# The first routing of a mixture-of-experts kernel takes the instruction order of the second

## The chip, the cores and the metric

One core of a Trainium2 chip runs the whole program. The metric is the device time of one execution in microseconds (us). Before the change it is 1435.56 us, the median of three executions (1433.5 to 1439.75).

The core has five engines, each with its own in-order queue of instructions: PE multiplies matrices, DVE works elementwise and reduces, ACT evaluates functions and copies, POOL (GpSimd) issues indirect transfers here, SP issues plain transfers. They meet through semaphores: an instruction may wait until a counter has reached a value, and all that is queued behind it on its engine waits too.

## The reference, cut to what matters

Sixteen sequences of 256 tokens of width 256 go through a half-weighted feed-forward layer, attention, and the same feed-forward layer again:

```python
x = x + 0.5 * ffn(layernorm(x), ...)
x = x + attn(layernorm(x), ...)
x = x + 0.5 * ffn(layernorm(x), ...)
```

`ffn` sends each token to 4 of 64 experts (the 4 highest of `logits + router_bias`, with normalised softmax scores as weights) and adds a shared expert of hidden size 512, through which every token goes.

## The kernel before, in words

The 4096 tokens are 32 tiles of 128, in 8 groups of 4 tiles (`NG = 8`, `GT = 4`). The program is a sequence of blocks: first routing, first experts, attention, second routing, second experts, combination. At the end of a block all engines meet. The change is in the first routing block, the function `route_and_shared` with `first_layer` true; the second routing is the same function with `late` true.

For each group g the block does this:

- **normalise** (DVE): the layer norm of four tiles, into `xn`. In the first layer its means come from `moments(i)` (DVE, eight tiles at a time) and its inverse root from `root(i)` (POOL).
- **flip_x**, then **logits_of** (PE): `xn` is transposed into `p_t`, ACT copies it into `xnT` (`keep_xnT`), PE multiplies it with the router's weights, ACT copies the logits (`keep_logits`).
- **choose** (DVE): the four experts of each token, as the one-hot planes `hot` and their sum `mask`.
- **count** (PE) with **open_tiles** (DVE), **base** (PE) with **place_tiles** (DVE), **planes** (PE): how many tokens each expert gets, which tiles of the sorted array they open, and where each lands. `planes` writes its results into `p_t[0]`, which `flip_x` of the next group overwrites; `flip_x(g + 1, 0)` therefore waits for `planes_read`, which the fourth instruction of `take_rows(g)` raises.
- **take_rows** (DVE): the row numbers of the sorted array. When they are there (`rows_ready`), POOL issues 16 indirect scatters (line 255), which write the group's tokens to `sorted_x`.
- **advance** (DVE): counters for the next group.
- **take_logits**, **shift_group** (DVE), **tangents** (ACT), **share_group** (DVE): the four weights of each token. In the first layer they travel with the token, so POOL waits for `shared_out` too. In the second layer `share_group` and `tangents` are not there, and the weights are made at the end.
- the shared expert: four times **up** (PE, two banks of `p_g` and `p_u` in turn), **silu** (ACT), **gate** (DVE), then two times **down** (PE, a single bank `p_d`) and **add_shared** (DVE). `up(g, c)` waits for the gate two steps before it, `down(g, h)` for the group's last gate and for the add before it.

The first block also clears `sorted_x`: 48 fills by SP in three parts. POOL waits for part 0 ahead of group 0, part 1 ahead of group 1 and part 2 ahead of group 4. `root(2)` stands on POOL's queue between the scatters of groups 1 and 2, `root(3)` between those of 3 and 4. POOL's last step in the block is to wait until all scatters have landed.

The order is written out by hand, per engine. In the first layer before, group g runs choose, up 0, count, up 1, base, up 2, planes, up 3, and then the transposes and logits of group g + 1. Group 6 and group 7 are different: up 3 of group 6 comes after the logits of group 7, and group 7 has a list of its own. In the second layer group g + 1 is chosen, counted and placed between the steps of group g's shared expert.

Of the kernel before, what the change touches and what calls it, by code (L numbers as in the profile page):

```python
# [25 lines left out]
NG = NT // GT  # L26
# [70 lines left out]
def route_and_shared(nc, mem, io, st, layer):  # L97
# [5 lines left out]
    with m.stack:  # L103
# [156 lines left out]
        def _(v):  # L260
# [172 lines left out]
            if first_layer:  # L433
# [5 lines left out]
                for g in range(NG - 1):  # L439
                    gate(g, 0)  # L440
                    if g:
                        add_shared(g - 1, 0)
                    normalise(g + 1)
                    open_tiles(g)
                    gate(g, 1)
                    take_logits(g)
                    shift_group(g)
                    if g:
                        add_shared(g - 1, 1)
                    place_tiles(g)  # L450
                    if g in (2, 4):
                        moments(g // 2 + 1)
                    gate(g, 2)
                    share_group(g)
                    take_rows(g)
                    if g < NG - 2:
                        gate(g, 3)
                    advance(g)
                    choose(g + 1)
                g = NG - 1  # L460
                gate(g - 1, 3)
                gate(g, 0)
                open_tiles(g)
                take_logits(g)
                shift_group(g)
                gate(g, 1)
                share_group(g)
                place_tiles(g)
                add_shared(g - 1, 0)
                take_rows(g)  # L470
                add_shared(g - 1, 1)
                advance(g)
                gate(g, 2)
                gate(g, 3)
# [38 lines left out]
        def _(act):  # L513
# [31 lines left out]
            for g in range(NG):  # L545
                silu(g, 0)
                if late and g + 1 < NG:
# [3 lines left out]
                if first_layer and g == NG - 1:  # L551
                    tangents(g)
                silu(g, 1)
                if first_layer and g < NG - 1:
                    tangents(g)
                silu(g, 2)
                if first_layer and g < NG - 2:
                    silu(g, 3)
                if first_layer and g < NG - 1:
                    keep_xnT(g + 1, 0)  # L560
                    keep_xnT(g + 1, 1)
                    keep_logits(g + 1)
                if late or g >= NG - 2:
                    silu(g, 3)
# [4 lines left out]
        def _(pe):  # L569
# [79 lines left out]
            if first_layer:  # L649
                for g in range(NG - 1):  # L650
                    up(g, 0)
                    if g:
                        down(g - 1, 0)
                    count(g)
                    up(g, 1)
                    if g:
                        down(g - 1, 1)
                    base(g)
                    up(g, 2)
                    planes(g)  # L660
                    if g < NG - 2:
                        up(g, 3)
                    flip_x(g + 1, 0)
                    flip_x(g + 1, 1)
                    logits_of(g + 1)
                g = NG - 1
                up(g - 1, 3)
                up(g, 0)
                count(g)
                up(g, 1)  # L670
                base(g)
                down(g - 1, 0)
                planes(g)
                down(g - 1, 1)
                up(g, 2)
                up(g, 3)
            else:
                up(0, 0)
                count(0)
                base(0)  # L680
                planes(0)
                for g in range(NG):
                    if g:
                        up(g, 0)
                    if g + 1 < NG:
# [1220 lines left out]
```

## Time and profile before

| | |
|---|---|
| median of three executions | 1435.56 us |
| the profiled execution | 1432.81 us, span 1431.0 us |
| mean granted clock of PE | 0.958 of 2.4 GHz |
| busy shares of the span | PE 87%, DVE 65%, POOL 61%, ACT 49% |

The span starts with the first routing. PE does its first transposes at 17.55 us, and its first transposes for the experts' block at 260.75 us. The second routing runs from 929.97 to 1153.58 us by the same two marks. "PE" rows are groups of matmuls in a row; a bracket at the end of a row tells how long the engine had been idle before it, and what released it. PEld are weight loads, which overlap matmuls.

### The profile page before, as it was taken

To read this page: it belongs to the slowest core of one execution; us is meant where nothing else is said; L and a number is where in the kernel's file an instruction comes from. 1 tells how busy PE (TensorE), PEld (TensorE's weight loads), DVE (VectorE), ACT (ScalarE), POOL (GpSimd) and SP (SyncE) were. 2 spreads that over 40 slices of the span, in tenths; PEclk is the share of its full clock that TensorE was granted. 3 is DMA by queue.
4 is the path that set the end of the run, shared out by engine and by line. 5 is a ranking of instruction groups with operands and counts; after the bars stand their busy time and mean duration, and the time that the engine had idled before them with its cause. 6 is when DMAs were issued, how large, how long until landed. Compare 5 with 4: busy or idle time off the path is not lost. (4 is left out here: it accounts for less than half of the span.)

```text
span 1431.0 us, 27528 instructions
## 1 busy us (share of the span) xinstructions
PE 1244.9 (87%) x7586; PEld 800.6 (56%) x7587; DVE 935.9 (65%) x3185; ACT 695.0 (49%) x1359; POOL 869.6 (61%) x950
## 2 busy tenths in 40 slices
PE   4999988699989757999999999689999989988882
PEld 2555555577767524454555554346656567666661
DVE  4887875345544458989898988367767443346665
ACT  1111110356656438888888888411111155555551
POOL 1466566444677538788778851036666647777773
PEclk9999989799999969999999999879999999999996
DMA  9993223689999803333232310033233378899997
GB/s 366 395 402 142 96 94 112 203 271 298 286 292 302 249 21 44 49 41 48 40 47 41 45 21 1 15 143 116 88 120 109 109 220 272 260 292 356 377 357 261
DMA packets 123973, 250.53 MB, mean 175 GB/s; under 512 B 23168, under 2 KB 72960, under 8 KB 122496
## 3 DMA queue, kind: packets, MB, share of 16 engines
q0 software_dynamic: 55296, 127.71, 30.3%
q1 hardware_dynamic: 61088, 104.89, 21.9%
q10 hardware_dynamic: 7520, 17.14, 3.5%
q8 instruction: 27, 0.44, 0.1%
q14 instruction: 42, 0.34, 0.1%
HBM read 134.58 MB, written 115.08 MB: 174 GB/s over the span
## 5 line engine op out<-in xcount | busy, mean ns | idle before, releaser
L255 POOL DMA_INDIRECT sorted_x<-r_xn,rows x256 | 261.3, 1021 | 190.4 <-DVE rows L355 104.5
L844 POOL DMA_INDIRECT results<-e_y,e_dest x192 | 187.7, 977 | 75.5 <-issue 45.9
L882 PE MATMUL e_p_u<-up,e_xT 128*128 x1536 | 208.9, 280 | 7.5 <-ACT e_hT L938 6.8
L882 PEld LDWEIGHTS e_p_u<-up,e_xT 128*128 128x128 f32 x1536 | 190.1, 195 | 12.7 <-issue 12.1
L1329 POOL DMA_INDIRECT x_res<-results,rows x104 | 166.4, 1600 | 25.8 <-issue 24.0
L1366 DVE TENSOR_REDUCE a_mx<-a_p_s 128x2 f32<-128x512 f32 x256 | 169.8, 681 | 16.4 <-PE a_p_s L1627 16.3
L945 ACT ACTIVATE e_y<-e_p_y 128x512 f32<-128x512 f32 x192 | 114.6, 598 | 130.0 <-DMA results<-e_y,e_dest 72.5
L874 PE MATMUL e_p_x<-ident,e_xt 128*128 128x128 f32 x768 | 128.0, 290 | 49.9 <-DMA e_xt<-sorted_x 45.7
L530 ACT ACTIVATE r_hT<-r_p_g 128x512 f32<-128x512 f32 x64 | 38.2, 597 | 264.7 <-PE r_p_u L576 264.7
L1528 ACT ACTIVATE a_prob<-a_p_e 128x512 f32<-128x512 f32 x256 | 146.7, 605 | 18.5 <-PE a_p_e L1638 16.9
L874 PEld LDWEIGHTS e_p_x<-ident,e_xt 128*128 128x128 f32 x768 | 82.4, 143 | 115.6 <-DMA e_xt<-sorted_x 67.2
L927 ACT ACTIVATE e_xT<-e_p_x 128x512 f32<-128x512 f32 x192 | 114.4, 596 | 61.0 <-PE e_p_x L874 57.8
L897 PE MATMUL e_p_y<-e_dn,e_hT 64*128 64x256 f32 x768 | 134.9, 429 | 0.0
L576 PE MATMUL r_p_g<-up,sup 128*128 128x512 f32 x256 | 132.6, 642 | 0.0
L576 PE MATMUL r_p_u<-up,sup 128*128 128x512 f32 x256 | 121.2, 596 | 0.0
L586 PE MATMUL r_p_d<-sdown,r_hT 128*128 128x256 f32 x512 | 116.3, 380 | 4.5 <-DVE r_hT L272 2.8
L586 PEld LDWEIGHTS r_p_d<-sdown,r_hT 128*128 128x128 f32 x512 | 96.3, 190 | 27.8 <-issue 11.8
L826 POOL DMA_DIRECT2D results<-e_y x96 | 64.1, 668 | 74.1 <-ACT e_y L945 61.1
L1627 PE MATMUL a_p_s<-a_qkT 128*128 128x256 bf16 x512 | 98.8, 276 | 5.8 <-DVE a_mx L1366 5.6
L1638 PE MATMUL a_p_e<-a_qkT 128*128 128x512 bf16 x256 | 97.6, 382 | 6.2 <-ACT a_qkT L1569 3.3
L1003 DVE COPY e_hT<-e_p_u 128x128 f32<-128x128 f32 x96 | 28.0, 292 | 108.8 <-PE e_p_u L889 108.8
L272 DVE TENSOR_TENSOR r_hT<-r_hT,r_p_u 128x512 f32<-128x512 f32 x64 | 43.8, 684 | 81.1 <-ACT r_hT L530 81.1
(195 smaller groups left out, 2240.5 us busy)
## 6 DMA issues: line engine op xcount, KB each, us to landing
sorted_x<-r_scratch SPq DMA_DIRECT2D x48, 528.0 KB, 16.4
e_xt<-sorted_x POOLq DMA_DIRECT2D x96, 264.0 KB, 4.7
e_xt<-sorted_x SPq DMA_DIRECT2D x96, 264.0 KB
e_dn<-in_dn SPq DMA_DIRECT2D x384, 64.0 KB
results<-e_y POOLq DMA_DIRECT2D x96, 256.0 KB, 4.0
yk<-results ACTq DMA_DIRECT2D x28, 512.0 KB, 5.9
up<-in_up SPq DMA_DIRECT2D x2, 4096.0 KB, 21.2
up<-in_up SPq DMA_DIRECT2D x8, 1024.0 KB, 5.3
```

Source lines behind the costliest of these rows:

```text
L255: pool.indirect_dma_start(io.sorted_x[:, :], bass.IndirectOffsetOnAxis(ap=st.rows[:, k, t:t + 1], axis=0), xn[:, t, :], None).then_inc(sca ...
L576: last = nc.tensor.matmul(dst[c % 2][:, :], st.sup[:, kc, w, c * P:(c + 1) * P], xnT[:, g * GW + kc * GT * P:g * GW + (kc + 1) * GT * P], ...
L586: last = nc.tensor.matmul(p_d[:, (j % 2) * D:(j % 2 + 1) * D], hT[g % 2][:, c, j * P:(j + 1) * P], st.sdown[:, c, :], start=(c == 0), stop ...
L844: pool.indirect_dma_start(io.results[:, :], bass.IndirectOffsetOnAxis(ap=dest[:, i:i + 1], axis=0), y[p % 4][:, j, :], None).then_inc(y_ou ...
L874: last = nc.tensor.transpose(p_x[b][:, j, c, :], xt[q][:, j, c * P:(c + 1) * P], st.ident[:, :])
L882: last = nc.tensor.matmul(p_u[b][:, j * P:(j + 1) * P], xT[b][:, j, c, :], st.up[:, ds(at[j] + c * 2 * F, 2 * F)], start=(c == 0), stop=(c ...
L897: last = nc.tensor.matmul(p_y[b][:, j, 0:D], hT[q][j * F:(j + 1) * F, :], dn[q][j * F:(j + 1) * F, :], start=True, stop=True)
L927: nc.scalar.activation(xT[b][:, :, :, :], p_x[b][:, :, :, :], ACT.Copy).then_inc(xT_copied, 1)
L945: nc.scalar.activation(y[q][:, :, :], p_y[q % 2][:, :, 0:D], ACT.Copy).then_inc(y_ready, 1)
L1329: pool.indirect_dma_start(X[:, t * D:(t + 1) * D], None, io.results[0:NX * P, :], bass.IndirectOffsetOnAxis(ap=st.rows[:, k, t:t + 1], axi ...
L1366: nc.vector.tensor_reduce(mx[:, q, REP * u:REP * u + REP], p_s[k % 2][:, :].rearrange("p (r t) -> p r t", r=REP), AX.X, ALU.max).then_inc( ...
L1528: nc.scalar.activation(prob[k // TB][:, k % TB, :], p_e[k % 2][:, :], ACT.Exp, scale=float(HD) ** -0.5)\
```

## The change

The first layer loses its own order. On PE the branch of the second layer is used for both. On ACT the transposes and logits of group g + 1 are copied right behind `silu(g, 0)` in both layers, and `tangents(g + 1)` stands between `silu(g, 1)` and `silu(g, 2)`; `tangents(0)` comes behind `silu(0, 0)`. On DVE the first layer's loop follows the second layer's, with three differences from it: `take_logits` and `shift_group` of group g + 1 come behind `open_tiles(g + 1)`, `share_group(g + 1)` comes behind `place_tiles(g + 1)`, and `moments(2)` and `moments(3)` stand at the end of groups 1 and 3. POOL's and SP's programs are the same as before. No instruction is added or taken away.

```diff
@@ vector, first layer @@
                 choose(0)
-                for g in range(NG - 1):
+                open_tiles(0)
+                take_logits(0)
+                shift_group(0)
+                normalise(1)
+                place_tiles(0)
+                share_group(0)
+                for g in range(NG):
+                    if g:
+                        gate(g - 1, 3)
+                    take_rows(g)
                     gate(g, 0)
+                    advance(g)
+                    if g + 2 < NG:
+                        normalise(g + 2)
                     if g:
                         add_shared(g - 1, 0)
-                    normalise(g + 1)
-                    open_tiles(g)
+                    if g + 1 < NG:
+                        choose(g + 1)
                     gate(g, 1)
-                    take_logits(g)
-                    shift_group(g)
                     if g:
                         add_shared(g - 1, 1)
-                    place_tiles(g)
-                    if g in (2, 4):
-                        moments(g // 2 + 1)
+                    if g + 1 < NG:
+                        open_tiles(g + 1)
+                        take_logits(g + 1)
+                        shift_group(g + 1)
                     gate(g, 2)
-                    share_group(g)
-                    take_rows(g)
-                    if g < NG - 2:
-                        gate(g, 3)
-                    advance(g)
-                    choose(g + 1)
-                g = NG - 1
-                gate(g - 1, 3)
-                gate(g, 0)
-                open_tiles(g)
-                take_logits(g)
-                shift_group(g)
-                gate(g, 1)
-                share_group(g)
-                place_tiles(g)
-                add_shared(g - 1, 0)
-                take_rows(g)
-                add_shared(g - 1, 1)
-                advance(g)
-                gate(g, 2)
-                gate(g, 3)
+                    if g + 1 < NG:
+                        place_tiles(g + 1)
+                        share_group(g + 1)
+                    if g in (1, 3):
+                        moments(g // 2 + 2)
+                gate(NG - 1, 3)
@@ scalar, loop over g @@
                 silu(g, 0)
-                if late and g + 1 < NG:
+                if first_layer and g == 0:
+                    tangents(0)
+                if g + 1 < NG:
                     keep_xnT(g + 1, 0)
                     keep_xnT(g + 1, 1)
                     keep_logits(g + 1)
...
                 silu(g, 1)
-                if first_layer and g < NG - 1:
-                    tangents(g)
+                if first_layer and g + 1 < NG:
+                    tangents(g + 1)
                 silu(g, 2)
...
@@ tensor: the branch of the second layer, now for both @@
             logits_of(0)
-            if first_layer:
...
+            up(0, 0)
+            count(0)
+            base(0)
+            planes(0)
+            for g in range(NG):
+                if g:
                     up(g, 0)
...
+                if g + 1 < NG:
                     flip_x(g + 1, 0)
                     flip_x(g + 1, 1)
+                if g:
+                    down(g - 1, 0)
+                if g + 1 < NG:
                     logits_of(g + 1)
...
                 up(g, 1)
+                if g:
+                    down(g - 1, 1)
+                if g + 1 < NG:
+                    count(g + 1)
                 up(g, 2)
+                if g + 1 < NG:
+                    base(g + 1)
                 up(g, 3)
...
+                if g + 1 < NG:
+                    planes(g + 1)
```

## Rows read from the trace of the kernel before

**Rows 1.** Stretches: us, busy of PE, PEld, DVE, ACT, POOL, granted clock, DMA.

```profile
202.70:212.40 9.70, 8.96 (x29) 6.52 (x30) 7.14 (x33) 1.58 (x3) 4.31 (x5) 0.50 0.16 54
...
946.00:956.50 10.50, 9.64 (x29) 6.74 (x30) 10.05 (x32) 1.58 (x3) 5.32 (x5) 0.51 0.11 39
...
968.14:1119.11 150.97, 150.81 (x613) 93.24 (x613) 110.86 (x357) 22.50 (x42) 102.27 (x97) 1.00 0.31 108
45.91:179.82 133.91, 127.66 (x512) 77.44 (x512) 108.44 (x376) 20.38 (x40) 83.29 (x82) 1.00 0.65 250
```

**Rows 2.** Waits of PE, first routing: us in total, times, longest us.

```profile
PE r_p_t L597 <- DVE r_scratch L343: 6.9, 7, 3.9
PE r_p_r L608 <- ACT up L522: 5.8, 8, 0.7
```

**Rows 3.** PE in order of time (start, us): how the first routing ends.

```profile
243.03 3.69 PE L586 MATMUL r_p_d<-sdown,r_hT 128*128 128x256 f32 x16 [0.69 <-DVE x_res L277]
260.75 2.15 PE L874 MATMUL e_p_x<-ident,e_xt 128*128 128x128 f32 x8 [14.03 <-DMA e_xt<-sorted_x]
```

**Rows 4.** POOL in order of time: three rows first routing, one second.

```profile
72.89 0.96 POOL L255 DMA_INDIRECT sorted_x<-r_xn,rows  x1 [5.12 <-DVE rows L355]
...
93.10 1.69 POOL L235 TENSOR_TENSOR rstd<-r_scratch 128x8 f32<-128x8 f32 x1
...
254.24 0.96 POOL L255 DMA_INDIRECT sorted_x<-r_xn,rows  x1 [0.30 <-issue]
...
1147.42 0.97 POOL L255 DMA_INDIRECT sorted_x<-r_xn,rows  x1 [0.30 <-issue]
```

**Rows 5.** PE in order of time: first routing's opening, then the second routing.

```profile
29.46 0.29 PE L616 MATMUL r_p_r<-ones_b,r_scratch 128*64 128x1 bf16 x4
...
941.35 0.28 PE L616 MATMUL r_p_r<-ones_b,r_scratch 128*64 128x1 bf16 x4
...
946.17 1.85 PE L597 MATMUL r_p_t<-ident,r_xn 128*128 128x128 f32 x8 [1.97 <-DVE r_scratch L343]
...
959.70 0.29 PE L616 MATMUL r_p_r<-ones_b,r_scratch 128*64 128x1 bf16 x4 [1.71 <-DVE r_scratch L320]
...
996.86 1.04 PE L597 MATMUL r_p_t<-ident,r_xn 128*128 128x128 f32 x8
...
1146.02 3.69 PE L586 MATMUL r_p_d<-sdown,r_hT 128*128 128x256 f32 x16 [0.69 <-DVE x_res L277]
```

**Rows 6.** DVE in order of time, first routing: group 0, then moments(2).

```profile
34.65 1.22 DVE L378 TENSOR_TENSOR r_scratch<-r_scratch 128x1024 f32<-128x1024 bf16 x1
...
37.46 0.14 DVE L333 TENSOR_TENSOR r_scratch<-r_p_r,r_scratch 64x1 f32<-64x1 f32 x1
...
38.91 0.17 DVE L393 TENSOR_SCALAR r_scratch<-r_scratch 128x16 f32<-128x16 f32 x1
...
40.34 0.42 DVE L340 TENSOR_SCALAR r_scratch<-r_p_t 128x256 f32<-128x256 f32 x1
...
88.34 2.69 DVE L283 BATCH_NORM_STATS2 r_scratch<-x_res 128x6 f32<-128x256 f32 x8
...
91.98 0.68 DVE L272 TENSOR_TENSOR r_hT<-r_hT,r_p_u 128x512 f32<-128x512 f32 x1
```

**Rows 7.** DVE in order of time, second routing: groups 1 and 2.

```profile
955.21 0.42 DVE L299 TENSOR_TENSOR r_scratch<-r_scratch,bias 128x256 f32<-128x256 f32 x1
...
993.24 0.69 DVE L272 TENSOR_TENSOR r_hT<-r_hT,r_p_u 128x512 f32<-128x512 f32 x1 [2.78 <-ACT r_hT L530]
...
995.21 0.42 DVE L343 TENSOR_TENSOR r_scratch<-r_scratch,r_p_t 128x256 f32<-128x256 f32 x1
...
1001.14 1.41 DVE L293 TENSOR_SCALAR r_xn<-x_res,mean,rstd 128x256 f32<-128x256 f32 x4
```

**Rows 8.** ACT in order of time, second routing: the logits of group 1.

```profile
952.41 0.38 ACT L526 ACTIVATE r_scratch<-r_p_r 128x256 f32<-128x256 f32 x1 [3.76 <-PE r_p_r L608]
```

**Rows 9.** All scatters of line 255: ns min/median/max, first and last start.

```profile
L255 POOL DMA_INDIRECT sorted_x<-r_xn,rows x256: 956/969/2126, 46.5 to 1147.4; - x128
```

More of the change, by code:

```diff
@@ L550, in _ @@
                     keep_logits(g + 1)
-                if first_layer and g == NG - 1:
-                    tangents(g)
                 silu(g, 1)
-                if first_layer and g < NG - 1:
-                    tangents(g)
+                if first_layer and g + 1 < NG:
+                    tangents(g + 1)
                 silu(g, 2)
[L557 to L564, printed above, removed]
+                silu(g, 3)
             if late:
@@ L648, in _ @@
             logits_of(0)
-            if first_layer:
-                for g in range(NG - 1):
-                    up(g, 0)
[L652 to L662, printed above, removed]
+            up(0, 0)
[4 more added lines that the diff above has]
+                if g:
+                    up(g, 0)
+                if g + 1 < NG:
                     flip_x(g + 1, 0)
                     flip_x(g + 1, 1)
+                if g:
+                    down(g - 1, 0)
+                if g + 1 < NG:
                     logits_of(g + 1)
[L666 to L669, printed above, removed]
                 up(g, 1)
[L671 to L674, printed above, removed]
+                if g:
+                    down(g - 1, 1)
+                if g + 1 < NG:
+                    count(g + 1)
                 up(g, 2)
+                if g + 1 < NG:
+                    base(g + 1)
                 up(g, 3)
[L677 to L685, printed above, removed]
-                        flip_x(g + 1, 0)
-                        flip_x(g + 1, 1)
-                    if g:
-                        down(g - 1, 0)
-                    if g + 1 < NG:
-                        logits_of(g + 1)
-                    up(g, 1)
-                    if g:
-                        down(g - 1, 1)
-                    if g + 1 < NG:
-                        count(g + 1)
-                    up(g, 2)
-                    if g + 1 < NG:
-                        base(g + 1)
-                    up(g, 3)
-                    if g + 1 < NG:
-                        planes(g + 1)
+                if g + 1 < NG:
+                    planes(g + 1)
             down(NG - 1, 0)
```

## The prediction, made blind

> **What bounds the kernel now.** I read the waits of PE in the first routing first, then PE and POOL in order of time at that block's end, and then the second routing, because the change gives the first routing the order that the second already has: its rows are the nearest price of the new order.
>
> In the first routing PE is the busy engine, but it stops twice per group. It waits for the fourth step of `take_rows` before the next group's transposes, 6.9 us in seven waits, and for ACT's copy of `xnT` before the logits, 5.8 us in eight [rows 2]. The longest, 3.9 us, is ahead of group 7, where no `up` is left to cover it, and behind it PE ran at a granted clock of 0.50, which is 1.2 GHz, for nearly 10 us [rows 1, 2]. Five groups took 133.91 us, so 26.78 each; the second routing did six in 150.97 us, 25.16 each, with PE busy for 150.81 of them [rows 1].
>
> The block's end is not PE's. PE's last matmul ended at 243.03 + 3.69 = 246.72, but the experts' first transposes came at 260.75, after 14.03 us of idle PE [rows 3]. In between POOL issued the scatters of group 7, the last ending at 254.24 + 0.96 = 255.20 [rows 4]. The next block's loads start behind that. So two things are to be had: PE's stops, and the late scatters of the last group.
>
> **The change, part by part.** I follow the new first routing through marks whose distances are rows.
>
> Opening, a loss. `count(0)` starts at 29.46 as before [rows 5]: all ahead of it is unchanged. In the second routing the transposes of group 1 come 946.17 - 941.35 = 4.82 us behind `count(0)` [rows 5]. The new first routing has more on DVE in that stretch: `take_logits` with `shift_group`, 37.46 - 34.65 = 2.81 us, and `share_group`, 40.34 - 38.91 = 1.43 us [rows 6]. Both stand ahead of `take_rows(0)`, whose fourth step frees `p_t[0]`. `share_group(0)` waits for the Tanh on ACT; `normalise(1)` and `place_tiles(0)` lie between it and `shift_group(0)`, so I cost that wait at nothing. It would hold `take_rows(0)`, and through it PE and POOL. The transposes of group 1 then start at 29.46 + 4.82 + 2.81 + 1.43 = 38.52.
>
> PE will have been idle for most of that stretch. The second routing's rows already hold what this does: behind the same stop it ran 10.5 us at 0.51 [rows 1]. From its transposes at 946.17 to `up(1, 0)` at 968.14 it took 21.97 us [rows 1, 5]. Of this 1.71 us is `count(1)` waiting for `choose(1)` [rows 5], which started at 955.21 behind `take_logits` although the logits were copied at 952.41 + 0.38 = 952.79 [rows 7, 8]. In the new first routing `take_logits` stands behind `choose`, which can start 2.42 us sooner, so this wait goes. `up(1, 0)` starts at 38.52 + 21.97 - 1.71 = 58.78. Before, it started at 45.91, the left edge of the stretch in [rows 1], though without group 1's counting done: the opening costs 12.9 us.
>
> Groups 1 to 6. The second routing's six took 150.97 us [rows 1]. The transposes lie behind `up(g, 0)` and the copies to `xnT` behind `down(g - 1, 0)`, so both stops go. Three things are added to that order. First, `share_group`, 1.43 us, falls into DVE's idle 2.78 us ahead of `gate(g, 3)` [rows 6, 7]. Second, `tangents(g + 1)` waits on ACT for `shift_group`, ahead of `silu(g, 2)`; behind it are `gate(g, 2)`, `place_tiles(g + 1)` and `up(g + 1, 0)`. No row shows that wait. From the order of the steps I estimate some 0.4 us of delay on DVE, so 2.78 - 1.43 - 0.4 = 0.95 us of idle time remain; for PE I bound it between nothing and 1 us a group and take nothing. Third, `moments`, 91.98 - 88.34 = 3.64 us [rows 6], is now ahead of `gate(g, 3)` in groups 1 and 3. It exceeds the idle time by 2.69, and the transposes have a margin: `p_t[0]` is free at 995.21 + 0.42 = 995.63, and they start at 996.86, 1.23 us later [rows 5, 7]. So PE stops for 2.69 - 1.23 = 1.46 us, twice: 2.92. The ends are nothing (if the margin is larger) and 2.69 each.
>
> POOL. `rows_ready` of group 1 comes sooner than before, when it released POOL at 72.89 [rows 4], but POOL must also have the second part of the fills. These had landed by then; how much earlier no row shows. At worst the scatters begin again at 72.89 and `root(2)`, queued behind them, ends where it did, at 93.10 + 1.69 = 94.79 [rows 4]. `normalise(4)` waits for it with all of DVE's next steps behind it. It comes 1001.14 - 993.24 = 7.90 us after `gate(g - 1, 3)` [rows 7], at about 58.78 + 25.16 + 2.69 + 7.90 = 94.5. So that wait is between nothing and 0.3 us, ahead of work with slack; I take nothing. A group's 16 scatters take 93.10 - 72.89 = 20.2 us [rows 4], under the 25.16 of a group, so POOL catches up.
>
> End of the block. `up(7, 0)` starts at 58.78 + 150.97 + 2.92 = 212.67. In the second routing POOL's last scatter ended at 1147.42 + 0.97 = 1148.39, 29.28 us after its `up(7, 0)` at 1119.11 [rows 1, 4]: 241.95 here. From the last scatter's end to the experts' first transposes the first routing took 260.75 - 255.20 = 5.55 us [rows 3, 4]. That gives 247.50. PE's last matmul, at 1146.02 + 3.69 in the second routing [rows 5], 30.60 us after `up(7, 0)`, would end at 243.27, inside that time. The experts thus start at 247.50 instead of 260.75, **13.25 us earlier**. What follows is unchanged and hangs on no earlier transfer that I could find, so the whole of it passes to the end. After a shorter stop the experts' opening may regain the high clock sooner; I put that at nothing.
>
> As a check by pieces: the opening loses 12.9 us, five groups give back 5 x (26.78 - 25.16) = 8.1, `moments` costs 2.9, and from group 6 on the old order needed 260.75 - 179.82 = 80.93 us where the new needs 25.16 + 29.28 + 5.55 = 59.99, 20.9 back. The sum is 13.2.
>
> Against the profiled execution, 1432.81 us, that is 1419.6; against the median, 2.75 us higher, 1422.3. I take 1421.
>
> **The rivals.**
>
> A: the new order does as well as the second routing in full, because the added DVE steps hide: without 2.81, 1.43 and 2.92 the gain is 20.4 us, 1414 by the middle of the two references. For it speaks that DVE has idle time; against it that the opening is a chain in which DVE comes last.
>
> B: the opening holds the low clock for all of group 0. It regained the high clock after some 10.5 us in the second routing [rows 1]; here the rest up to 58.78, some 9.8 us, would take twice as long. The gain falls to 3.5 us, 1431: no difference that can be told.
>
> C: POOL stays the last. With DVE denser beside the scatters each could take longer. The trace's median is 969 ns and its longest 2126 [rows 9]; if the last 16 were all of the longest kind, they would end 16 x 1.16 = 18.5 us later, and the time would be 1439, 5 us above before; more if earlier groups stretch too. Against it: the second routing ran the same order and its scatters count in the same median. The Trainium skill, page SBUF — State Buffer, section "Who interferes with whom", has a rule that would lead there: VectorE in a two-port mode holds the ports that it shares with GpSimd for the whole instruction, and GpSimd cannot write descriptors meanwhile. By that rule the scatters should stretch; the trace agrees for single scatters at most.
>
> D, slower: DVE becomes the bound of each group. Place: ahead of `gate(g, 3)` and `take_rows(g + 1)`, for which the transposes of the next group wait in groups 1 to 6. It decides once the stops exceed the 13.25 us gained, that is 2.2 us in each of six groups, for which DVE has to come 2.2 + 1.23 + 0.95 = 4.4 us later than I count; slower by 7 us needs 1.2 us more. At 7 us it costs 6 x 4.8 = 28.9 us, so 1450. Against it: the work counted is taken from rows, and what is added to the second routing's order is only `share_group`, 1.43, the small steps of `shift_group`, and the wait for the Tanh.
>
> **How the numbers follow.** Forecast 0.70, A 0.08, B 0.11, C 0.05, D 0.06. The forecast's own ends: with `moments` in full (2.5 more), the wait on ACT at 1 us a group (6 more) and the median as reference the time is 1431; with no stop at `moments` and the profiled execution as reference 1417. The range is 1414 to 1431: it takes these in, B's time and most of A. A change under 0.5%, some 7 us, cannot be told from none here. Faster than that has forecast and A, 0.78; within it B and 0.03 of C, 0.14; slower 0.08.
>
> **What the profile would show.** Right: transposes of group 1 near 38.5 us with a clock of 0.5 behind them, `up(1, 0)` near 58.8, groups of 25.2 us with two stops of 1.5 us ahead of the transposes of groups 3 and 5, no wait for the copies of `xnT`, the last scatter ending near 242 and the experts' transposes near 247.5. Wrong: stops in every group (D, or ACT's wait), `count(1)` still waiting, scatters longer than 969 ns (C), the high clock returning only near 59 (B), or an experts' block longer than before.

## The result and the profile after

The changed kernel takes 1420.03 us (median of six executions, 1419.38 to 1423.83) against 1433.81 us (1431.26 to 1439.75) for the kernel before: a ratio of 0.990 with a 95% interval of 0.9881 to 0.9919, or 13.8 us. The forecast was 1421 us, 13.25 us less than the middle of its two references, in a range of 1414 to 1431.

| | before | after |
|---|---|---|
| span of the profiled execution, us | 1431.0 | 1417.8 |
| experts' first transposes (end of the first routing), us | 260.75 | 246.50 |
| from there to the attention's first matmul, us | 244.18 | 241.07 |
| attention, us | 425.04 | 424.76 |
| second routing, us | 223.61 | 223.57 |
| second experts and combination, us | 277.42 | 281.90 |

The first routing lost 14.25 us. The two stretches that hold an experts' block moved by -3.11 and +4.48 us, though the change doesn't touch their instructions, and the span fell by 13.2 in all. I call the start of the experts' first transposes **the mark** below; it tells small effects in the first routing apart better than the whole time does.

PE in order of time in the kernel after (start, duration in us, then the row as in the groups above):

```profile
28.92 0.29 PE L605 MATMUL r_p_r<-ones_b,r_scratch 128*64 128x1 bf16 x4
...
37.51 1.94 PE L586 MATMUL r_p_t<-ident,r_xn 128*128 128x128 f32 x8 [2.82 <-DVE r_scratch L343]
...
57.60 1.98 PE L565 MATMUL r_p_g<-up,sup 128*128 128x512 f32 x4
...
87.77 1.06 PE L586 MATMUL r_p_t<-ident,r_xn 128*128 128x128 f32 x8 [1.39 <-DVE r_scratch L343]
...
139.51 1.06 PE L586 MATMUL r_p_t<-ident,r_xn 128*128 128x128 f32 x8 [1.39 <-DVE r_scratch L343]
...
211.22 1.98 PE L565 MATMUL r_p_g<-up,sup 128*128 128x512 f32 x4
...
238.14 3.69 PE L575 MATMUL r_p_d<-sdown,r_hT 128*128 128x256 f32 x16 [0.69 <-DVE x_res L277]
246.50 2.11 PE L834 MATMUL e_p_x<-ident,e_xt 128*128 128x128 f32 x8 [4.67 <-DMA e_xt<-sorted_x]
```

These are the prediction's marks: `count(0)`, the transposes of group 1, `up(1, 0)`, the transposes of groups 3 and 5 with the only stops ahead of transposes after the opening, `up(7, 0)`, and the end. Where [rows 3] had 14.03 us of idle PE ahead of the experts, 4.67 us are left.

Stretches of the kernel after (us, busy of PE, PEld, DVE, ACT, POOL, granted clock, DMA share, GB/s):

```profile
34.00:37.50 3.50, 0.39 (x1) 0.13 (x2) 3.14 (x13) 0.00 (x0) 0.00 (x0) 0.50 1.03 416
37.50:47.40 9.90, 9.21 (x29) 6.75 (x30) 9.48 (x39) 1.58 (x3) 4.10 (x4) 0.50 1.06 381
47.40:57.60 10.20, 10.20 (x34) 4.33 (x33) 7.56 (x25) 1.90 (x4) 7.76 (x9) 0.99 1.03 395
57.60:211.22 153.62, 150.84 (x613) 93.08 (x612) 128.11 (x441) 23.34 (x48) 104.53 (x101) 1.00 0.57 214
```

In the opening PE stood nearly idle and then ran 9.9 us at a granted clock of 0.50. The six groups from `up(1, 0)` to `up(7, 0)` took 153.62 us, of which PE was idle for 2.78, the two stops of 1.39. The low stretch that stood ahead of the last group [rows 1] is gone.

Waits of PE in the first routing (us in total, times, longest):

```profile
PE r_p_t L586 <- DVE r_scratch L343: 5.6, 3, 2.8
...
PE r_p_r L625 <- DVE r_scratch L334: 3.4, 1, 3.4
...
PE r_p_r L597 <- ACT up L518: 1.4, 2, 0.7
```

The wait for the copies of `xnT` went from eight times, 5.8 us [rows 2], to two, those of groups 0 and 1. The 6.9 us ahead of the transposes became 5.6, half of it in the opening.

POOL in order of time, then the one DVE row that waits for it:

```profile
71.19 1.11 POOL L255 DMA_INDIRECT sorted_x<-r_xn,rows  x1 [7.92 <-DMA sorted_x<-r_scratch]
...
92.27 1.67 POOL L235 TENSOR_TENSOR rstd<-r_scratch 128x8 f32<-128x8 f32 x1
...
217.80 0.96 POOL L255 DMA_INDIRECT sorted_x<-r_xn,rows  x1 [4.18 <-DVE rows L355]
222.04 0.97 POOL L255 DMA_INDIRECT sorted_x<-r_xn,rows  x1 [3.28 <-issue]
...
239.76 0.96 POOL L255 DMA_INDIRECT sorted_x<-r_xn,rows  x1 [0.30 <-issue]
243.39 2.24 POOL L782 DMA_DIRECT2D e_xt<-sorted_x  x4 [2.67 <-POOLq L103]
```

```profile
94.08 1.51 DVE L293 TENSOR_SCALAR r_xn<-x_res,mean,rstd 128x256 f32<-128x256 f32 x4 [1.03 <-POOL rstd L235]
```

Group 1's scatters now wait for the second part of the fills, not for DVE as in [rows 4], and `normalise(4)` waits 1.03 us for `root(2)` behind them. POOL's last scatter ends at 240.72, PE's last matmul at 238.14 + 3.69 = 241.83.

### The profile page after: what moved, and what is told of

Same layout as the page of the kernel before. It is cut to its first block and busy times, and to the rows that moved or that the text cites. A ratio compares the mean times of both kernels' runs of the same rounds, so it can differ in the third digit from the quotient of the medians.

```text
span 1417.8 us, 27522 instructions
## 1 busy us (share of the span) xinstructions
PE 1243.9 (88%) x7586; PEld 802.2 (57%) x7587; DVE 936.1 (66%) x3185; ACT 696.8 (49%) x1359; POOL 872.8 (62%) x950
## 5 line engine op out<-in xcount | busy, mean ns | idle before, releaser
L255 POOL DMA_INDIRECT sorted_x<-r_xn,rows x256 | 264.3, 1032 | 172.6 <-issue 80.3
L1488 ACT ACTIVATE a_prob<-a_p_e 128x512 f32<-128x512 f32 x256 | 146.7, 605 | 18.5 <-PE a_p_e L1598 16.9
L956 DVE TENSOR_TENSOR e_h<-e_sg,e_p_u 128x128 f32<-128x128 f32 x96 | 27.5, 286 | 103.0 <-ACT e_sg L892 98.6
```

Of the source, the lines that this page charges most:

```text
L255: pool.indirect_dma_start(io.sorted_x[:, :], bass.IndirectOffsetOnAxis(ap=st.rows[:, k, t:t + 1], axis=0), xn[:, t, :], None).then_inc(sca ...
L1488: nc.scalar.activation(prob[k // TB][:, k % TB, :], p_e[k % 2][:, :], ACT.Exp, scale=float(HD) ** -0.5)\
```

## The experiments

Every kernel below is the changed one with the edit named. Gains are against the kernel before: at the mark from the profiled execution (before: 260.75), in time from the medians of one comparison.

| kernel | mark, us | gain at the mark | gain in time | ratio, 95% interval |
|---|---|---|---|---|
| changed kernel | 246.50 | 14.25 | 13.78 | 0.9881 to 0.9919 |
| e7_after, unaltered | 246.38 | 14.37 | 12.74 | 0.9888 to 0.9942 |
| e12_after, unaltered | 247.91 | 12.84 | 17.94 | 0.9846 to 0.9915 |
| e1_split | 244.86 | 15.89 | 14.10 | 0.9873 to 0.9925 |
| e2_fill | 249.38 | 11.37 | 9.86 | 0.9894 to 0.9949 |
| e3_pad3 | 269.19 | -8.44 | -8.06 | 1.0014 to 1.0071 |
| e4_tail | 253.60 | 7.15 | 9.87 | 0.9892 to 0.9950 |
| e5_early | 246.09 | 14.66 | 16.01 | 0.9863 to 0.9917 |
| e9_open | 244.66 | 16.09 | 18.91 | 0.9847 to 0.9918 |
| e10_cover | 255.46 | 5.29 | 8.31 | 0.9928 to 0.9984 |
| e11_root | 240.92 | 19.83 | 20.92 | 0.9820 to 0.9883 |
| e6_pad1, one execution | 253.45 | 7.30 | 1.15 | none |
| e8_short, one execution | 247.07 | 13.68 | 9.52 | none |

What is gained at the mark arrives at the end: over the eleven kernels with several executions the gain in time is 1.0 us more than that at the mark on average, 5.1 apart at most. The prediction's "what follows is unchanged" holds to that accuracy. For e6 and e8 only the marks are used below.

> The changed kernel once more, unaltered, for a second trace of it. The first routing should repeat its marks within 1 us: transposes of group 1 at 37.5, the two stops of 1.39 us, the experts' first transposes at 246.5. The time behind the first routing should differ by some us from the first trace, if the experts' blocks vary on their own (they took 241 and 282 us in that trace against 244 and 277 before); if they do not vary, these numbers repeat within 0.5 us.

> The changed kernel unaltered, on the chip of the rearranged one, as its reference: experts' first transposes at 246.4 to 246.5 us as in both executions seen so far, the time 1420 to 1421. Should the two times lie within 3 us of each other although the first marks differ by 7, the experts' block gives back what the routing gains.

The repeats give the changed kernel's own spread: three medians of 1420.03, 1420.85 and 1415.90 us, marks of 246.50, 246.38 and 247.91. In e12 the 3 us bound that I had set for "the experts' block gives back what the routing gains" was met by a hair (e11 below: 1412.92 against 1415.90, marks 7 us apart); with a spread of 5 us between repeats that decides nothing, and the table speaks against it.

### What ends the block: POOL's scatters or PE

In the changed kernel the last four scatters of group 7 are left out, which frees POOL four scatters sooner and changes nothing on PE or DVE.

```diff
+                    if first_layer and g == NG - 1 and k == K - 1:
+                        continue
...
-            pool.wait_ge(scattered, K * NT * 16)
+            pool.wait_ge(scattered, K * NT * 16 - (GT * 16 if first_layer else 0))
```

> The changed kernel without the last four of group 7's 16 scatters in the first routing (the fourth choice of its tokens is left out). POOL's last scatter then ends 5 us sooner, at 235.7. Theory: PE and DVE end the block at 242.6, and POOL's scatters are no longer the bound; the experts' first transposes move by less than 1 us from 246.5. Rival: POOL sets the end as in the forecast (last scatter's end plus 5.55 us), and the transposes come 4 to 5 us sooner, at 242.

PE, then POOL, in order of time, without the four scatters:

```profile
238.67 3.69 PE L577 MATMUL r_p_d<-sdown,r_hT 128*128 128x256 f32 x16 [0.69 <-DVE x_res L279]
247.07 2.00 PE L836 MATMUL e_p_x<-ident,e_xt 128*128 128x128 f32 x8 [4.71 <-DMA e_xt<-sorted_x]
```

```profile
235.28 0.96 POOL L257 DMA_INDIRECT sorted_x<-r_xn,rows  x1 [0.30 <-issue]
243.92 2.25 POOL L784 DMA_DIRECT2D e_xt<-sorted_x  x4 [7.68 <-POOLq L103]
```

POOL was done at 236.24, 4.5 us sooner than in the changed kernel, and only waited longer for the other engines: 7.68 us instead of 2.67. The mark stayed 4.71 us behind PE's last matmul (4.67 in the changed kernel) while its distance from the last scatter went from 5.78 to 10.83. So PE, with the add behind its last matmul, ends the block now, not POOL. It is close: 240.72 + 5.55, POOL's way by the distance of [rows 3, 4], gives 246.27 against the 246.50 measured.

POOL's first load for the experts tells the same. In the kernel before it started 2.34 us behind the last scatter's end at 255.20:

```profile
257.54 2.24 POOL L822 DMA_DIRECT2D e_xt<-sorted_x  x4 [2.34 <-POOLq L103]
```

In the changed kernel it started 2.67 us behind the last scatter (243.39), without the four scatters 7.68, but 1.56 us behind PE's last matmul in both (243.39 - 241.83 and 243.92 - 242.36).

### The stops behind the moments

`moments` was cut in halves, one at the end of each of groups 0 to 3 (e1). Then one (e6) or three (e3) idle products of 1.25 us were put on DVE in each of groups 0 to 6, behind `share_group`; their result is not used.

```diff
# e1
-                    if g in (1, 3):
-                        moments(g // 2 + 2)
+                    if g < 4:
+                        half(g // 2 + 2, g % 2)
# e6: range(1), e3: range(3)
                         share_group(g + 1)
+                        for _ in range(3):
+                            link(nc.vector.tensor_tensor(pick, hot.rearrange("p (k t e) -> p k t e", k=K, e=E),
...
```

> The changed kernel with the means of groups 4 to 7 taken in halves: four tiles at the end of group 0 and four with the variance steps at the end of group 1, and the same in groups 2 and 3 (before: eight tiles at the end of groups 1 and 3). Theory: the two stops of PE ahead of the transposes, 1.39 us each in the changed kernel, come from DVE being late by more than its idle time (0.95) and the margin of the transposes (1.23), 2.2 us together; a half is 1.35 us or, with the variance steps, 2.3, so the stops fall to 0.1 or less, the experts' first transposes come 2.8 us sooner (243.7 instead of 246.5) and the time falls by 2.8 us, to 1417.2. Rival: the stops are covered later, since POOL or the block's end sets the pace: the stops go, but the experts' transposes stay within 0.5 us of 246.5.

> The changed kernel with one more elementwise step of 1.25 us on DVE behind share_group(g + 1) in groups 0 to 6. Theory: 1.25 lies inside the 2.2 us that DVE has to give, so the plain groups get no stop; the two stops behind moments grow to 2.6 us, and the rows of group 7 come 0.3 us later: the experts' first transposes at 249.3 us, up to 4.6 us later for each stop that also drops the clock. Rival: there is no margin, each us costs one: 255 us and stops in every group.

> The changed kernel with three more elementwise steps of 1.22 us (1024 columns, into a scratch tile that is written anew before its next use) on DVE behind share_group(g + 1), 3.75 us in each of groups 0 to 6. Theory: DVE has 2.2 us to give in a plain group before PE stops. So stops of 1.5 us ahead of the transposes of groups that had none, 1.39 + 3.75 = 5.1 us behind the two groups with moments, and rows of group 7 that are 2.8 us later: the experts' first transposes at 263 us instead of 246.5, the time near 1436. Rival 1: there is no margin and each us costs one: 7 x 3.75 = 26 us, the transposes at 273. Rival 2: DVE is hidden, under 3 us in all.

The transposes of groups 3 and 5, PE in order of time: first halved moments, then one product more, then three more, here with groups 4, 6 and 7 too.

```profile
87.49 1.06 PE L597 MATMUL r_p_t<-ident,r_xn 128*128 128x128 f32 x8
...
137.94 1.06 PE L597 MATMUL r_p_t<-ident,r_xn 128*128 128x128 f32 x8
```

```profile
90.28 1.94 PE L590 MATMUL r_p_t<-ident,r_xn 128*128 128x128 f32 x8 [2.65 <-DVE r_scratch L343]
...
144.81 1.94 PE L590 MATMUL r_p_t<-ident,r_xn 128*128 128x128 f32 x8 [2.58 <-DVE r_scratch L343]
```

```profile
95.00 1.94 PE L590 MATMUL r_p_t<-ident,r_xn 128*128 128x128 f32 x8 [5.09 <-DVE r_scratch L343]
...
123.22 1.07 PE L590 MATMUL r_p_t<-ident,r_xn 128*128 128x128 f32 x8 [1.57 <-DVE r_scratch L343]
...
153.60 1.94 PE L590 MATMUL r_p_t<-ident,r_xn 128*128 128x128 f32 x8 [5.12 <-DVE r_scratch L343]
...
183.21 1.06 PE L590 MATMUL r_p_t<-ident,r_xn 128*128 128x128 f32 x8 [1.56 <-DVE r_scratch L343]
...
209.83 1.06 PE L590 MATMUL r_p_t<-ident,r_xn 128*128 128x128 f32 x8 [1.35 <-DVE r_scratch L343]
```

With halves both stops are gone, and the way from the transposes of group 2 to the mark is 244.86 - 62.12 = 182.74 us instead of 246.50 - 61.14 = 185.36: 2.62 us, where 2.78 stood. The mark itself came only 1.64 us sooner, since that execution's opening was 1 us later. In the whole time 2.6 us don't show.

The products lengthen the stops by what they take, as the theory of a fixed margin has it: 1.39 + 1.25 gives 2.64, measured 2.65 and 2.58; with three, 1.39 + 3.75 gives 5.14, measured 5.09 and 5.12. The margin itself is shown too: in groups 4 and 6, which have no moments ahead of them, one product makes no stop and three make 1.57 and 1.56 us, so DVE had 3.75 - 1.57 = 2.18 us to give, just the 0.95 + 1.23 of the prediction. What I had left out is the clock. Behind stops of 1.39 us the transposes take 1.06 us (granted clock 1.00), behind these 1.94 (0.50, which is 1.2 GHz), and the group costs some 1.6 us on top (e6: 116.98 - 90.28 = 26.70 us to the next transposes, 25.11 in the changed kernel).

So rival D's mechanism works, and it is nearer than I wrote: three products, 3.75 us of DVE a group, made the kernel slower than before by 0.14 to 0.71%. Between e6 (7.3 us gained at the mark) and e3 (8.44 lost) the sign changes, by a straight line, near 2.4 us a group, a rough estimate from one execution each; I had put it at 4.4. D's sum gave every group the full margin, which the two with moments have used up, and no price to the clock.

### The cover over the copies of xnT

`down(g - 1, 0)` went back behind the logits, so that nothing lies between a group's transposes and its logits.

```diff
-                if g:
+                if g and late:
                     down(g - 1, 0)
                 if g + 1 < NG:
                     logits_of(g + 1)
+                if g and first_layer:
+                    down(g - 1, 0)
```

> One step of the change undone: in the first routing the down matmuls of the group before stand behind logits(g+1) again, so that TensorE has nothing between the transposes of a group and its logits while ScalarE and VectorE copy them out of PSUM. Theory (the down matmuls hide that copy): TensorE stops for about 0.74 us ahead of the logits of each of groups 2 to 7, 6 x 0.74 = 4.4 us, and the experts' first transposes move from 246.50 to about 250.9. Rival (the logits come earlier, choose(g+1) starts sooner, and the two stops behind the moments shrink by as much): the sum stays and the experts start at 246 to 248.

PE in order of time, groups 3 and 5:

```profile
88.34 1.06 PE L586 MATMUL r_p_t<-ident,r_xn 128*128 128x128 f32 x8 [1.39 <-DVE r_scratch L343]
90.14 3.06 PE L597 MATMUL r_p_r<-rw,up 128*128 128x64 f32 x16 [0.74 <-ACT up L518]
93.00 5.98 PE L575 MATMUL r_p_d<-sdown,r_hT 128*128 128x256 f32 x16
...
145.36 1.06 PE L586 MATMUL r_p_t<-ident,r_xn 128*128 128x128 f32 x8 [1.29 <-DVE r_scratch L343]
147.16 2.00 PE L597 MATMUL r_p_r<-rw,up 128*128 128x64 f32 x16 [0.74 <-ACT up L518]
```

The stops came back in every group (the wait for ACT: eight times, 6.0 us), 4.6 us more than with the cover, as the theory said; but the mark moved by 8.96. In group 3 the two short stops, 1.39 and 0.74 us close together, were followed by a drop of the clock (granted 0.61 from 93 to 99 us): logits 3.06 instead of 2.00, `down` 5.98 instead of 3.67, 3.4 us in one group. In group 5 nearly the same pair was not, and why the one and not the other is open. Another 1.0 to 1.5 us is spread over the groups and not accounted for.

### The opening

First another filling of PE: `up(0, 1)` ahead of the transposes of group 1.

```diff
             up(0, 0)
             count(0)
+            if first_layer:
+                up(0, 1)
             base(0)
             planes(0)
...
-                up(g, 1)
+                if g or late:
+                    up(g, 1)
```

> The changed kernel with up(0, 1) moved into the gap of the first layer's opening, between count(0) and base(0); nothing else moves. Theory: the opening is a chain through DVE (choose, open, weights, place, take_rows), and the low clock behind it is its second cost. The transposes of group 1 then start at 37.5 us as before, count(1) waits for choose(1), and up(1, 0) starts at 57.6 if the clock still falls, or 2.5 us sooner (55.1) if the filled gap keeps it high, as transposes and logits would then take 3.1 instead of 5.6 us. Rival: the opening is bound by the amount of PE work, so 3.7 us of it put into the gap bring up(1, 0) to 53.9 in either case.

PE in order of time:

```profile
37.88 1.71 PE L586 MATMUL r_p_t<-ident,r_xn 128*128 128x128 f32 x8 [2.92 <-DVE r_scratch L343]
40.28 3.68 PE L597 MATMUL r_p_r<-rw,up 128*128 128x64 f32 x16 [0.69 <-ACT up L518]
...
49.00 0.38 PE L605 MATMUL r_p_r<-ones_b,r_scratch 128*64 128x1 bf16 x4 [5.05 <-DVE r_scratch L320]
```

Neither number for `up(1, 0)` came: the mark is 2.9 us later. The transposes stood where they were, since they wait for DVE, and the work taken to fill that gap was missing at the next one, ahead of `count(1)`, which now waits 5.05 us for `choose(1)`. The opening is DVE's chain, and PE's filling can only be moved along it.

Then the change in parts: the old order for groups 0 to 5, group 6 as a change-over and the new order for group 7 (e4), or the old one for group 0, group 1 as the change-over and the new order behind it, with the moments halved and early (e5).

```diff
# tensor; e4: start = 7, e5: start = 2; the old order for the groups ahead
+            start = 6 + 1 if first_layer else 0
+            for g in range(start):
+                up(g, 0)
...
+                flip_x(g + 1, 1)
+                logits_of(g + 1)
...
-            for g in range(NG):
+            for g in range(start, NG):
```

> The order of before for groups 0 to 5 of the first routing; group 6 is a change-over in which group 7 is chosen, counted and placed ahead of group 7's shared expert; group 7 runs as in the changed kernel. So only the late order is changed, without the new opening and without the stops at moments. Theory: most of the gain lies here, since the old order spent 3.9 us of stop, 10 us at the low clock and then the late scatters of group 7 from group 6 on. Walked through with the rows of before, up(7, 0) starts near 209 us, group 7's rows are ready near 219, and the experts' first transposes come near 248.5 us instead of 260.75: 12 us less than before, about the changed kernel's time. Rival: the gain comes from the stops in all groups, about 1.6 us each; then this kernel has two groups' share and the stop ahead of group 7, 8 us, and the experts' transposes come near 252.5.

> Group 0 of the first routing in the order of before, group 1 as the change-over (group 2 is chosen, counted and placed ahead of group 2's shared expert), groups 2 to 7 in the new order; means of groups 4 to 7 in halves, and normalise(4) behind gate(2, 2), since root(2) stands behind the scatters of group 1. Theory: the new order's loss is its opening, where group 0 is counted with nothing beside it; the change-over needs 31.3 us from up(s, 0) to up(s + 1, 0), as it did at group 6 in the kernel with only the tail changed, so up(2, 0) comes at 45.9 + 31.3 = 77.2 instead of 82.8 us, the transposes of group 3 at 83.3 instead of 87.8, and, with only 0.5 us of stops instead of 1.39, the experts' first transposes at 241 instead of 246.5: 5.4 us less than the changed kernel. Rival: what was idle in the opening moves on to group 1, and up(2, 0) comes at 82.8 as before; then only the moments' 1 us is won.

POOL in order of time with the new order at the tail alone (e4), then PE with the old order for group 0 (e5):

```profile
203.12 0.96 POOL L255 DMA_INDIRECT sorted_x<-r_xn,rows  x1 [2.17 <-DVE rows L366]
...
221.15 0.96 POOL L255 DMA_INDIRECT sorted_x<-r_xn,rows  x1 [0.30 <-DVE rows L366]
...
247.05 0.96 POOL L255 DMA_INDIRECT sorted_x<-r_xn,rows  x1 [0.30 <-issue]
```

```profile
42.26 1.07 PE L650 MATMUL r_p_t<-ident,r_xn 128*128 128x128 f32 x8 [0.44 <-DVE r_scratch L354]
...
77.01 3.07 PE L629 MATMUL r_p_g<-up,sup 128*128 128x512 f32 x4
...
86.74 1.94 PE L650 MATMUL r_p_t<-ident,r_xn 128*128 128x128 f32 x8 [4.94 <-DVE r_scratch L354]
```

The tail alone gives half, 7.15 us at the mark not the 12 expected and nearer to the rival's. The rows of group 7 were there at about 221 us, but POOL was in group 6's scatters from 203.12 until 225, so its last ended at 248.01, and there POOL does end the block: the mark is 5.59 us behind it. In the changed kernel POOL began group 6's scatters at 192.72; whether the missing half comes from there or from the other groups, no run separates. With the old order for group 0 the opening's stop is gone and `up(2, 0)` came at 77.01, as the theory had it (77.2; the rival 82.8). But a stop of 4.94 us, with the low clock behind it, stands ahead of group 3, and the mark is only 0.4 us sooner than in the changed kernel: DVE's work had moved, as the rival said, though one group later than it said.

Last, the opening rearranged. `choose(1)` and the tiles of group 1 are done as soon as their inputs are there, PE fills with `up(0, 1)` and `up(0, 2)` beside `choose(1)`, and the moments go in halves between the adds. In e11 the halves for groups 4 and 5 both stand in group 1, and `normalise(6)` behind `gate(4, 2)`.

```diff
# e9, vector (shared by e11)
                 choose(0)
                 open_tiles(0)
-                take_logits(0)
-                shift_group(0)
                 normalise(1)
                 place_tiles(0)
+                take_rows(0)
+                take_logits(0)
+                shift_group(0)
+                gate(0, 0)
+                choose(1)
+                advance(0)
                 share_group(0)
...
+                gate(0, 1)
+                open_tiles(1)
...
+                for g in range(1, NG):
...
# e9, tensor (shared by e11)
                 up(g, 1)
+                early = first_layer and g == 0
+                if early:
+                    up(0, 2)
+                    count(1)
...
# e9 to e11, vector
-                    if g + 2 < NG and g != 2:
+                    if g + 2 < NG and g not in (2, 4):
                         normalise(g + 2)
...
-                        half(3 if g == 3 else 2, 1 if g == 2 else 0)
+                        half(2 if g == 1 else 3, 1 if g == 3 else 0)
...
-                    if g == 2:
-                        normalise(4)
+                    if g in (2, 4):
+                        normalise(g + 2)
...
-                    if g == 3:
-                        half(3, 1)
+                    if g == 1:
+                        half(2, 1)
```

> The opening is put in another order, with the same instructions: VectorE does choose(1) and the second group's tiles as soon as their inputs are there, between the first shared expert's gates, and group 0's own counting no longer stands ahead of them; TensorE fills with up(0,1) and up(0,2) beside choose(1); the moments are split in halves between add_shared's parts. Theory (the opening loses time because TensorE waits for VectorE's choice and copies in a poor order): group 1's transposes start near 33.7 us (37.51 in the changed kernel), group 2's near 57 (61.14), no stops behind the moments, the experts' first transposes near 240 (246.50), the time near 1414. Rival (VectorE's work ahead of group 1 is the bound, and another order only moves it, as with the early moments): the stops come back in groups 1 to 3, the experts' first transposes stand at 245 or later, the time is 1418 to 1422.

> The rearranged opening again (its transposes of group 1 at 33.73 us and the experts' first at 244.66), with what it lost later taken out. There, the second half of the moments of groups 4 and 5 stood in group 2, POOL's root(2) waited 3.22 us for it, root(3) came as much later, and normalise(6) waited 5.06 us for root(3) with choose(5) behind it: 4.7 us on TensorE. Here both halves for groups 4 and 5 stand in group 1, those for 6 and 7 in groups 2 and 3, and normalise(6) stands behind gate(4, 2), as normalise(4) does behind gate(2, 2). Theory (the loss hung on root alone): groups of 25.1 us without stops, transposes of group 7 at 182.7, the experts' first at 182.7 + 56.8 = 239.5, 7 us before the changed kernel's; the time about 1411. Rival (VectorE has no room for the moments wherever they stand): stops ahead of the transposes of groups 2 to 4, the experts' first transposes at 243 or later.

e9, POOL, DVE and PE in order of time; then e11, PE:

```profile
96.36 1.67 POOL L235 TENSOR_TENSOR rstd<-r_scratch 128x8 f32<-128x8 f32 x1 [3.22 <-DVE r_scratch L62]
```

```profile
143.28 1.50 DVE L304 TENSOR_SCALAR r_xn<-x_res,mean,rstd 128x256 f32<-128x256 f32 x4 [5.06 <-POOL rstd L235]
```

```profile
33.73 1.94 PE L614 MATMUL r_p_t<-ident,r_xn 128*128 128x128 f32 x8 [1.98 <-DVE r_scratch L354]
...
145.53 5.38 PE L603 MATMUL r_p_d<-sdown,r_hT 128*128 128x256 f32 x16 [2.77 <-DVE x_res L277]
```

```profile
33.62 1.94 PE L614 MATMUL r_p_t<-ident,r_xn 128*128 128x128 f32 x8 [1.98 <-DVE r_scratch L354]
...
83.83 1.06 PE L614 MATMUL r_p_t<-ident,r_xn 128*128 128x128 f32 x8 [1.86 <-DVE r_scratch L354]
```

In e9 the opening did what was expected (33.73 and 57.16 for the transposes of groups 1 and 2), but POOL and DVE then waited for each other through `root`, and 4.7 us were lost in group 5, so the mark was 244.66 and not 240. With `root` fed sooner (e11) the mark came to 240.92; one stop of 1.86 us is left ahead of group 3, behind the half of the moments that now ends group 1, and the mark is 1.4 us from the 239.5 expected. e11 takes 1412.92 us (1410.01 to 1416.39), a ratio of 0.982 to 0.9883: faster than before by 20.9 us. Against the unaltered kernel in the same comparison, 1415.90, it is 3.0 us ahead with overlapping intervals, so only the mark, 7.0 us sooner, shows it to be better.

## Why the prediction held, and where its steps missed

| step | predicted | after |
|---|---|---|
| `count(0)` starts | 29.46 | 28.92 |
| transposes of group 1 | 38.52 | 37.51 |
| `up(1, 0)` | 58.78 | 57.60 |
| six groups with two stops | 153.89 (2 x 1.46) | 153.62 (2 x 1.39) |
| `normalise(4)` waits for POOL | 0 to 0.3 | 1.03 |
| `up(7, 0)` | 212.67 | 211.22 |
| POOL's last scatter ends | 241.95 | 240.72 |
| PE's last matmul ends | 243.27 | 241.83 |
| experts' first transposes | 247.50 | 246.50 |

**The opening's loss held in kind**: a late chain of DVE (e2), and 9.9 us of low clock behind it, not the whole of group 0 as rival B had it. It was 1.2 us too large. Of this 0.54 us lies ahead of `count(0)`, which I had called unchanged. Another 0.47 us came off because I added `take_logits` and `share_group` in full, 4.24 us, to the second routing's 4.82, which would give 28.92 + 4.82 + 4.24 = 37.98. In that 4.82 DVE waits for PE, 0.38 us ahead of its row at 944.23; in the new opening `share_group` stands in that place and DVE doesn't wait.

**The groups held**: no wait for the copies, two stops of 1.39 us for 1.46, and by e1 they hang on the moments alone. That `share_group` and the wait on ACT cost nothing is borne out by the 2.78 us that are all of PE's idle time in the six groups, and the margin by e3. A cost that I hadn't priced is the clock: it fell behind stops that were 1.2 us longer (e6), and in one group of e10, where the cover was gone.

**The step that failed is the end of the block.** I took POOL's last scatter plus 5.55 us as what sets the mark, with PE "inside that time". By e8 it is PE's last matmul plus 4.7 us; taking four scatters away brought nothing. That the number came out right is luck: both ways end within 0.3 us of each other. The rows on record could have warned me. In the second routing the experts' first transposes, at 1153.58, come 5.19 us behind its last scatter and 3.87 us behind PE's last matmul; by that 3.87, PE's way gives 243.27 + 3.87 = 247.14, and POOL's gave 247.50. Two ways so close can't be told apart by rows, and the 5.55 came from a block in which POOL alone was late.

**`normalise(4)`** waited 1.03 us and not 0 to 0.3: DVE came 1.45 us sooner than I had it (93.05 for 94.5), POOL only 0.85 (93.94 for 94.79), as the fills held its scatters until 71.19. No stop of PE follows, so it cost nothing here; e9 shows what such a wait costs when it grows to 5.06 us.

**What follows was not quite unchanged**: the stretches with the experts' blocks moved by -3.11 and +4.48 us. They vary by as much between executions of one program (first stretch 241.07, 237.47 and 239.83 us; last stretch 281.90, 286.99 and 280.73). But all three lie on the same side of before, 244.18 and 277.42, and of the kernel before there is one trace, so whether the change has a part in it is not shown. The two stretches together took 521.60 us before and 522.97, 524.46 and 520.56 after, so nearly nothing of it reaches the time. Why they vary is open.

Rival A fell since the opening and the moments cost about what was counted. But these losses lay in the order, not in the amount of work: e11, with the same work in another order, gains 20.9 us, A's 20.4. For C, all scatters of the kernel after (ns min, median, max):

```profile
L255 POOL DMA_INDIRECT sorted_x<-r_xn,rows x256: 954/966/2126, 42.4 to 1129.7; - x128
```

The median and the longest are not longer than in [rows 9]. Single scatters stretched a little more often: the first routing's 128 took 130.3 us together instead of 127.3, with a median of 960 ns in both. So C's 18.5 us did not come, and whether the 3 us come from DVE no run shows. The Trainium skill's rule on the ports that VectorE and GpSimd share (SBUF — State Buffer, "Who interferes with whom") is not seen at work in the median of the trace, 966 ns for 969.

## What to carry to other kernels

A distance from one engine's last instruction to the next block's first holds only where that engine comes last. If two engines end within a us of each other, take work from one of them and see whether the mark moves: only that told PE from POOL here. When work is moved ahead on an in-order engine, ask what it feeds on other queues (here `root` on POOL) and not only where there is room for it. A short cover over a wait can be worth more than the wait itself where the clock falls behind it, as in one group of e10.

## What the runs showed of the hardware

- PE kept 2.4 GHz over single stops of 1.39, 1.57 and 1.86 us (transposes behind them 1.06 or 1.07 us, granted clock 1.00) and ran at 1.2 GHz behind 2.58, 2.65, 5.09 and 5.12 us (1.94 us, granted clock 0.50). Behind one of 2.16 us, ahead of group 2 in e3, the transposes took 1.26 us at 0.78. Stops of 1.39 and 0.74 us in close succession were followed by the low clock in one group and not in another; so were the 0.68, 0.58 and 1.98 us of e9's opening (1.94 us at 0.50).
- The first rise of the clock moves from execution to execution of one program: `count(0)` started at 28.92, 28.95 and 30.02 us in three executions of the changed kernel, and the whole first routing shifts with it. It is read from durations: the second half of `up(0, 0)` just ahead took 1.88, 1.88 and 2.71 us, and the first half 3.68, 3.51 and 3.73 us where later ones take 1.98; the granted clock reads 1.00 in this stretch and doesn't show it. The Trainium skill, page TensorE: Matmul & The Clock Gate, section "What's actually happening", says that the rise depends on when the first matmul falls against a watch that isn't tied to the kernel's start. The three starts, 1.1 us apart in one program, agree with that.
- POOL paused for 3.28 us behind the first scatter of group 7 (the row at 222.04), with no releaser named. With the new order at the tail alone (3.29 us, at 229.35) and in the second routing (3.29 us, at 1111.86) a pause stands at the same place, ahead of group 7's second scatter. I have no cause for it.
